# The second combine with half of its sums on TensorE, and its loads issued in the block ahead of it

**Profiler page.** The page is one execution under the profiler, slowest core; times in us unless marked ns, Lnnn a source line. Parts: engine busy times, 40 slices in busy tenths (PEclk is TensorE's granted clock), DMA queues, the critical chain, the costliest instruction groups (busy, mean ns, idle before and its releaser), DMA issues. The chain is left out here.

```text
span 1389.4 us, 22716 instructions
## 1 busy us (share of the span) xinstructions
PE 1127.7 (81%) x4693; PEld 734.5 (53%) x4693; DVE 901.6 (65%) x2712; ACT 567.9 (41%) x1424; POOL 577.1 (42%) x581
## 2 busy tenths in 40 slices
PE   6999946986889999997798879948594489999910
PEld 2443325984568888875443335423473267777700
DVE  4666654746934444442788886667677777777737
ACT  3554535523635555543233320001362346555623
POOL 0000002111065555552777749028362147777623
PEclk9999977987889999998999999979796599999965
DMA  6000012129045555565444423220364123333363
GB/s 200 1 0 0 0 37 87 63 66 316 4 131 159 158 161 158 160 145 198 146 133 133 133 90 46 54 85 0 99 186 154 33 69 107 107 103 105 93 239 149
DMA packets 111127, 149.65 MB, mean 108 GB/s; under 512 B 37327, under 2 KB 90927, under 8 KB 110143
## 3 DMA queue, kind: packets, MB, share of 16 engines
q1 hardware_dynamic: 90306, 90.13, 20.0%
q0 software_dynamic: 20736, 58.49, 15.8%
HBM read 100.49 MB, written 48.08 MB: 107 GB/s over the span
## 5 line engine op out<-in xcount | busy, mean ns | idle before, releaser
L761 POOL DMA_INDIRECT e_xg<-x_d,slot_tok x144 | 136.7, 949 | 134.0 <-DVE e_wcol L859 96.1
L798 PE MATMUL e_pH<-R,e_xT 128*128 x576 | 153.6, 390 | 2.1 <-DVE e_xT L854 1.6
L1361 POOL DMA_INDIRECT R<-y_d,slot_of x128 | 126.6, 989 | 60.7 <-issue 38.1
L2309 POOL DMA_INDIRECT e_xg<-x_d,slot_tok x80 | 77.6, 970 | 72.6 <-SPq L2299 34.4
L798 PEld LDWEIGHTS e_pH<-R,e_xT 128*128 128x128 f32 x576 | 99.2, 192 | 15.9 <-issue 6.9
L864 DVE TENSOR_TENSOR e_hh<-e_sg,e_pH 128x128 f32<-128x128 f32 x144 | 41.5, 288 | 88.5 <-ACT e_sg L828 87.4
L854 DVE COPY e_xT<-e_pX 128x256 f32<-128x256 f32 x144 | 61.1, 424 | 50.0 <-PE e_pX L788 31.5
L838 ACT ACTIVATE e_yo<-e_pY,e_wcol 128x256 f32<-128x256 f32 x144 | 68.4, 475 | 58.6 <-DMA y_d<-e_yo 40.8
L2314 POOL DMA_INDIRECT y_d<-e_yo,slot_dst x80 | 79.4, 993 | 30.0 <-issue 21.3
L427 POOL TENSOR_TENSOR mx_y_rs<-mx_y_var,half 128x32 f32<-128x32 f32 x1 | 5.4, 5434 | 205.1 <-DVE mx_y_var L418 205.1
L2342 PE MATMUL e_pH<-R,e_xT 128*128 x320 | 87.1, 396 | 4.3 <-DVE e_hb L2451 3.0
(11 more groups left out here) (375 smaller groups left out, 2652.7 us busy)
## 6 DMA issues: line engine op xcount, KB each, us to landing
y_d<-e_yo SPq DMA_DIRECT2D x144, 128.0 KB
R<-in_W SPq DMA_DIRECT2D x32, 256.0 KB
R<-y_d SPq DMA_DIRECT2D x16, 512.0 KB, 11.1
x<-in_x SPq DMA_DIRECT2D x1, 4096.0 KB, 14.3
x_d<-mx_work SPq DMA_DIRECT2D x8, 512.0 KB, 3.0
x<-x_d SPq DMA_DIRECT2D x8, 512.0 KB, 8.2
R<-in_w13T SPq DMA_DIRECT2D x1, 4096.0 KB, 17.0
R<-in_rope SPq DMA_DIRECT2D x4, 1024.0 KB, 11.5
```

The costliest lines, as they stand in the source:

```text
L761: pool.indirect_dma_start(xg[t % 8][:, :], None, T["x1_d"], bass.IndirectOffsetOnAxis(ap=T["slot_tok"][:, t:t + 1], axis=0)).then_inc(x_in ...
L798: mm = pe.matmul(pH[r][:, 0:D], xT[r][:, k, :], w, start=k == 0, stop=k == KD - 1)
L1361: pool.indirect_dma_start(yg[t % RING][:, k * D:(k + 1) * D], None, T["y_d"], bass.IndirectOffsetOnAxis(ap=T["slot_of"][:, t, k:k + 1], ax ...
L2309: pool.indirect_dma_start(xg[s % 8][:, :], None, T["x3_d"], bass.IndirectOffsetOnAxis(ap=T["slot_tok"][:, s:s + 1], axis=0)).then_inc(x_in ...
```

**Old kernel.**

- median of 3 runs: 1389.25 us (1389.2 to 1391.12)
- the profiled execution's own time: 1391.19 us
- its span, first to last instruction: 1389.4 us
- granted TensorE clock, mean share of full speed: 0.899
- busy: TensorE / VectorE / ScalarE / GpSimd: 81% / 65% / 41% / 42%
- scatter of the experts' block, issue to landing, median: 2.4 us
- load of `y_d` in the combine, issue to landing, median: 11.1 us
- store of the output in the combine, issue to landing, median: 2.6 us

**Computes.**

```python
# the second mixture of experts, for each token n with experts topk_idx[n, 0:2]
sel = jnp.take_along_axis(expert_out, topk_idx[:, :, None], axis=1)
y_flat = jnp.sum(sel * topk_w[:, :, None], axis=1)
...
x = _layernorm(x + _L1_ffn_ref(x, ...), axis=-1)   # mean, variance over 256; eps 1e-5
```

**Modification.** Groups 1, 3, 5 and 7 are summed on TensorE: for each pair of tiles three products with the identity (choice 0, choice 1, residual) accumulate in one PSUM bank. VectorE's statistics and ScalarE's normalisation of these groups read PSUM. Groups 0, 2, 4 and 6 are added on VectorE as before. The sixteen loads move from the combine's SP program to a new SP program in the block of `experts1`, behind waits for all scatters; their semaphores are made before that block.

```diff
@@ experts1, block
                 for i in range(YO):
                     pool.wait_ge(y_stored[i], 16 * (n // YO))
 
+            @block.sync
+            def _(sp):
+                for i in range(YO):
+                    sp.wait_ge(y_stored[i], 16 * (n // YO))
+                for g in range(NT // GT):
+                    for k in range(2):
+                        rows = T["y_d"][n * P + k * N:n * P + (k + 1) * N, :].rearrange("(p i) d -> p i d", i=NT)
+                        sp.dma_start(T["y_tok"][:, k, GT * g:GT * (g + 1), :], rows[:, GT * g:GT * (g + 1), :]).then_inc(T["y_in"][g], 16)
+
@@ combine1
+        on_pe = [g for g in range(G4) if g % 2 == 1]
+        pair = lambda ap, t: ap[:, t:t + 2, :].rearrange("p t d -> p (t d)")
+
+        with ExitStack() as pctx, nc.Block() as block:
+            pS = [pctx.enter_context(nc.psum_tensor(f"{pre}pS{i}", [P, BANK], F32)) for i in range(2 * len(on_pe))]
+
+            def summed(t):
+                g, i = t // GT, t % GT
+                if g in on_pe:
+                    return pS[2 * on_pe.index(g) + i // 2][:, (i % 2) * D:(i % 2 + 1) * D]
+                return x[:, t, :]
+
             @block.sync
             def _(sp):
-                for g in range(G4):
-                    for k in range(K):
-                        sp.dma_start(y[:, k, GT * g:GT * (g + 1), :], rows(k, g)).then_inc(y_in[g], 16)
                 for g in range(G4):
                     sp.wait_ge(out_done, GT * (g + 1))
                     sp.dma_start(out_rows(g), x[:, GT * g:GT * (g + 1), :]).then_inc(stored, 16)
                 sp.wait_ge(stored, 16 * G4)
+
+            @block.tensor
+            def _(pe):
+                for n, g in enumerate(on_pe):
+                    pe.wait_ge(y_in[g], 32)
+                    for half in range(2):
+                        t = GT * g + 2 * half
+                        bank = pS[2 * n + half]
+                        pe.matmul(bank[:, :], ident[:, :], pair(y[:, 0], t), start=True, stop=False)
+                        pe.matmul(bank[:, :], ident[:, :], pair(y[:, 1], t), start=False, stop=False)
+                        pe.matmul(bank[:, :], ident[:, :], pair(x, t), start=False, stop=True).then_inc(pe_sum, 1)
@@ combine1, VectorE
                 for g in range(G4):
                     t = slice(GT * g, GT * (g + 1))
-                    dve.wait_ge(y_in[g], 16 * K)
-                    own.step(dve.tensor_tensor(y[:, 0, t, :], y[:, 0, t, :], y[:, 1, t, :], ALU.add))
-                    own.step(dve.tensor_tensor(x[:, t, :], x[:, t, :], y[:, 0, t, :], ALU.add))
+                    if g not in on_pe:
+                        dve.wait_ge(y_in[g], 32)
+                        own.step(dve.tensor_tensor(y[:, 0, t, :], y[:, 0, t, :], y[:, 1, t, :], ALU.add))
+                        own.step(dve.tensor_tensor(x[:, t, :], x[:, t, :], y[:, 0, t, :], ALU.add))
                     if g > 0:
                         shifts(g - 1)
                     for i in range(GT):
-                        own.mark(dve.bn_stats(st[i % 2][:, :], x[:, GT * g + i, :]))
+                        if g in on_pe and i % 2 == 0:
+                            dve.wait_ge(pe_sum, 2 * on_pe.index(g) + i // 2 + 1)
+                        own.mark(dve.bn_stats(st[i % 2][:, :], summed(GT * g + i)))
@@ combine1, ScalarE
-                    act.activation(x[:, t, :], x[:, t, :], ACT.Identity, scale=rs[:, t:t + 1],
+                    act.activation(x[:, t, :], summed(t), ACT.Identity, scale=rs[:, t:t + 1],
@@ network
+        T["y_tok"] = R[:, :].rearrange("p (k t d) -> p k t d", k=2, t=NT)
+        T["y_in"] = [sem(f"y_in{g}") for g in range(NT // GT)]
         experts1(nc, T, SLOTS1, "e1_")
-        T["y_tok"] = R[:, :].rearrange("p (k t d) -> p k t d", k=2, t=NT)
```

More of the change, by code:

```diff
@@ L2465, in combine1 @@
 def combine1(nc, T, out_rows, pre):
-    K, G4 = 2, NT // GT
+    G4, BANK = NT // GT, 2 * D
     with ExitStack() as ctx:
@@ L2469, in combine1 @@
         S = Sems(nc, ctx, pre)
-        x, y = T["x1"], T["y_tok"]
+        x, y, y_in, ident = T["x1"], T["y_tok"], T["y_in"], T["ident"]
         st = [sb(f"st{i}", [P, 6]) for i in range(2)]
@@ L2473, in combine1 @@
         var, rs, shift = sb("var", [P, NT]), sb("rs", [P, NT]), sb("shift", [P, NT])
[L2474 to L2478, removed]
+        own_sem, var_done, rs_done, shift_done = S("own"), S("var"), S("rs"), S("shift")
+        pe_sum, dve_sum, out_done, stored = S("pe_sum"), S("dve_sum"), S("out"), S("stored")
+        on_pe = [g for g in range(G4) if g % 2 == 1]
[7 more added lines that the diff above has]
+                return x[:, t, :]
             @block.sync
             def _(sp):
-                for g in range(G4):
-                    for k in range(K):
-                        sp.dma_start(y[:, k, GT * g:GT * (g + 1), :], rows(k, g)).then_inc(y_in[g], 16)
                 for g in range(G4):
```

**Effect.** New time over old: 0.9962, so close to no change.

| | before | after |
|---|---|---|
| median of 17 runs each, us | 1390.07 (1385.7 to 1392.21) | 1384.37 (1378.93 to 1390.21) |
| ratio | | 0.9962, 95% interval 0.9949 to 0.9976 |
| span of the profiled execution, us | 1389.4 | 1388.4 (its own time 1390.21) |

The ratio means 5.3 us less of 1390 (3.3 to 7.1). The profiled execution of the changed kernel is the longest of its 17: it came to the last scatter 4.86 us later than the one of before, with TensorE's granted clock at 0.85 against 0.89 between 800 and 1000 us, in stages that the change does not touch. In the six traces of this document the last scatter starts anywhere from 1324.28 to 1331.89 us. So the traces are compared from the last scatter on, in three stretches: A from the start of the last scatter to VectorE's first add, B from there to the last shift, C from there to the end of the span.

What follows compares the result with a forecast made beforehand. The prediction took one VectorE chain of eight groups to bound the kernel's end, behind the last scatter, the block's end and the loads of y. 1389.25 + 1.9 (start) - 5.2 (groups) gave 1386.0 us, range 1381.5 to 1389.8.

Steps and rivals of the forecast that it cites:

- The groups: VectorE's four odd groups: each loses 2.45 us of adds but gives 1.3 us, as the root's wait shows; 5.2 us together.
- The start: Combine's start after the experts' block: near 1341.8 us, not 1339.93, so 1.9 us lost, with no waiting for y afterwards.
- The slower end that the forecast feared: Whole 5 us gap follows SP's issue, combine starts at 1344.6, PSUM statistics cost more: about 1391 us.
- That the issue bounds the start: End of the experts' block: it cannot come before SP has issued the sixteenth load, about 1339 us.
- TensorE's price: TensorE's sums: six products of 512 columns for a group, 0.63 us each, about 3.8 us.
- its lead: TensorE against VectorE's some 9 us for two groups: even at twice the price TensorE keeps ahead, not holding VectorE up.
- The sum: Whole kernel: 1389.25 + 1.9 - 5.2 = 1386.0 us.
- The feared 0.15 us for statistics read from PSUM: VectorE's statistics in the slower end: each read from PSUM costs 0.15 us more, sixteen times, 2.4 us.

**Why the prediction was right in direction and too small.**

The change made the kernel 5.3 us faster (ratio 0.9962, 0.9949 to 0.9976); 3.3 us were forecast. The main cause is that VectorE's chain of eight groups, which ends the kernel, went from 44.17 to 39.13 us, because four groups no longer add. The full gain needs both parts of the change. With the loads moved alone the kernel took 1390.18 us against 1390.5, and the chain 44.15 us. With the sums moved alone it took 1388.62 us (ratio 0.9982, 0.9962 to 1.0002), and the chain 41.69 us, since VectorE waited 2.6 us for sums whose y came late.

**The groups: right.** The forecast was that an odd group is shorter by 1.3 us and not by the 2.45 of its two adds, because these had hidden VectorE's wait for GpSimd's root (the power -1/2 of the variance); four groups, 5.2 us. In the trace the chain is 5.04 us shorter, and VectorE waits five times for the root, 5.6 us, where it waited once, 1.1 us. With the shift moved behind three tiles' statistics four of these waits vanished, the chain took 35.52 us and the kernel 1380.61 us, 0.9933 of before.

**The start: wrong, and here lies the difference.** The forecast had the combine start 1.9 us later relative to the experts' end: SP issues sixteen loads until about 12 us after the last scatter, and then 2 to 3 us of block end follow. The first half held: the issue ended 11.76 us after the last scatter's start. The second did not: VectorE began 0.44 us after SP's issue had ended, and 0.43 to 0.44 us in all three kernels that issue sixteen loads there. Before the change 5.5 us lay between the landing of the scatters and the next block's first instruction; but for these 0.44 us they now ran beside SP's issue. So the start came 0.7 us earlier (12.20 against 12.90 us after the last scatter), not 1.9 later. How much of the 0.7 is the change's is open: with sixteen loads issued there the issue took 9.04 to 10.19 us in the traces, and the start 11.98 to 13.12 us. The slower end that the forecast feared, the whole gap behind the issue, did not come either; its start at 1344.6 was added up half a microsecond too high, as the issue's end at 1339 and the gap of 5 us give 1344.1.

**That the issue bounds the start: right.** With only eight loads issued in the experts' block the combine began 8.10 us after the last scatter, and the kernel took 1381.23 us, 0.9936 of before.

**TensorE's price: too small, and its lead partly luck.** The forecast took 0.63 us for a product and 3.8 us for a group's six. The row that it used, of an earlier stage's products, counts instructions, and a product of 512 columns is two of them: that line makes 64 products and has 128 instructions. At full clock one product comes every 0.86 us (six in 5.2 us), and the first three of the changed kernel, right after TensorE's idle time, took 5.2 us alone. VectorE needs 9.5 us for two groups, so TensorE is ahead from the second of its groups on. In the first, whose six products took 8.0 us, over twice the forecast's 3.8, it was only just in time: the second sum ended at 1352.05 us, and VectorE read it at 1352.16, after a wait of 1.17 us for the root. With that wait taken away by the later shift, VectorE waited 1.31 us for the same sum. Without the early loads, both sums of that group came too late.

**The sum.** 1.9 - 5.2 gave 3.3 us of gain; the trace's tail shows 0.7 + 5.04 + 0.12 = 5.86, and the runs 5.3. The 0.12 lie behind the last shift, where ScalarE's four tiles take 1.93 us from PSUM against 2.07 from SBUF. The feared 0.15 us for statistics read from PSUM did not come: 431 ns in the median against 427 from SBUF.

**What to carry to other kernels.**

Before taking an operation off the engine that ends the kernel, look at what it hides: from the start of the variance to the shift it was 2.59 us with the adds and 1.29 without them, so nearly half of the 2.45 us became a wait, until the shift was put behind other work. An issue moved into an earlier block lengthens that block by what exceeds the block's own way to its end: here 9.26 us for sixteen loads stood against 5.5 us, and 4.12 us for eight fitted beside it. Other splits were not run, and with eight VectorE waited 1.6 us for sums whose y came later. And when work goes to an engine that stood idle, count its instructions for one product: here there were two, and the first three products ran at half of the clock.

**What the runs showed of the hardware.**

TensorE's clock: the stretches of the changed kernel (TensorE's busy us and instructions, granted clock, DMA share, GB/s):

```profile
1332.00:1344.00 12.00, 0.00 (x0) 0.51 0.79 295
1344.00:1349.30 5.30, 5.21 (x6) 0.50 1.03 410
1349.30:1354.00 4.70, 4.70 (x12) 1.00 1.03 411
```

After some 13 us without work the engine ran its first six instructions, three products, at 0.50, the lower of its two levels (1.2 GHz), and went on at 1.00 (2.4 GHz). Twelve instructions then fit into less time than six before.

GpSimd's root of 128 x 4 numbers takes 1.01 to 1.05 us when VectorE is idle and 1.91 to 1.95 us when VectorE's adds run beside it. Where VectorE made the shift only after the statistics of three tiles, the root ran beside these statistics instead, and took 1.01:

```profile
1351.64 0.43 DVE L2536 BATCH_NORM_STATS2 c_st<-c_pS 128x6 f32<-128x256 f32 x1
1351.82 1.01 POOL L2548 TENSOR_TENSOR c_rs<-c_var,half 128x4 f32<-128x4 f32 x1 [3.45 <-DVE c_var L2541]
```

The Trainium skill, "SBUF — State Buffer", section "Who interferes with whom", says that a VectorE instruction with two SBUF inputs contends with a GpSimd instruction that reads SBUF, and that one with at most one such input, outside VectorE's 2-port modes, does not; the section "SBUF: two separate sides" says that whichever starts first has the shared ports for its whole instruction, and the other waits. The trace agrees: the adds have two inputs in SBUF, and beside them the root takes 0.9 us longer; the statistics in the rows above read PSUM, and beside them it takes no longer than when VectorE is idle.
